# Decoder layer on one core: where the exponential's scale comes from, which engine empties the value banks, and when a pair's row maxima are turned

## The chip, the cores and the metric

One core of one Trainium2 chip runs the whole program. Time is the device time of one launch in microseconds (us); the kernel before took 2984.65 us, median of 3 runs (2984.0 to 2987.18). The engines are named as in the profile: PE (TensorE, matmuls and transposes), DVE (VectorE), ACT (ScalarE), POOL (GpSimd) and SP (here only a queue of DMAs). PSUM is one tensor, `bank`, of eight banks of 128 x 512 f32; nearly everything in SBUF is cut out of one tensor, `arena`, so these two names stand in most rows of the trace.

## The reference, cut to what matters

A decoder layer with three residual blocks: an attention in which every intermediate is quantised to 8 bits by a power-of-two scale of the whole tensor, a cross attention, and a feed-forward block. Only the first one is touched by the change:

```python
def _pot_scale(x):
    m = jnp.maximum(jnp.max(jnp.abs(x)), 1e-08)
    return jnp.exp2(jnp.ceil(jnp.log2(m / INT8_MAX)))
def fq_floor(x):
    s = _pot_scale(x)
    return jnp.clip(jnp.floor(x / s), -128.0, INT8_MAX) * s
...
dots = jnp.einsum('bhnd,bhmd->bhnm', q, k) * temp      # 8 batches, 16 heads, 512 x 512
dots = fq_floor(dots)
attn = jax.nn.softmax(dots, axis=-1)
attn = fq_floor(attn)
out = jnp.einsum('bhnm,bhmd->bhnd', attn, v)           # 64 columns for each head
out = fq_floor(fq_floor(out) @ fq_round(w_out))
```

Since a scale depends on the largest element of the whole tensor, the work falls into stages with a barrier of all engines between them: a tensor's peak must be known before its first element can be quantised.

## The kernel before, in words

Every stage goes over 8 batches (`batches`, `through`: a loop over pairs of batches, `through` with the first and last one written out). Two stages matter here.

**The score stage** (between `barrier(..., 5)` and `barrier(..., 6)`, from about 716 to 1089 us of the span). For each of 128 heads (8 batches x 16) PE makes four score tiles of 128 x 512 (L921). DVE (`quantise`, L1745) turns each tile into int8 in `dq8` and takes the maximum of every row into `ymax`. ACT (`sums`, L1314) makes `Exp(scale * dq8 + bias)` of each tile with a row sum as accumulator; the value itself goes to a dump, only the sum is kept. The bias, minus the row's maximum, comes from `pair_max`, once for a pair of heads: a cast of eight columns to int8 (L1731) and a product with a factor (L1734). `pair_max` is called in two steps, behind the first and second tile of the next pair, so that another tile lies between a result and what reads it. `dq8` has four slots: DVE may start a head when ACT has finished the head four before (`sum_done`). The int8 tiles go out to DRAM through SP.

**The weight stage** (from `barrier(..., 6)` to `barrier(..., 7)`, from about 1103 to 1454 us). For each head s ACT (`weigh`, L1336) makes the four Exp tiles again, now in f32, from int8 tiles loaded by SP. DVE (`floor_weights`) quantises all four in one instruction (L1803), PE transposes the sixteen 128 x 128 blocks into PSUM (L938, `weights_turned`), DVE takes them out in one instruction (`turned_out`, L1788), and PE multiplies them by the values (L949, `values_of_head`). Two heads share one 128 x 512 bank of outputs, out of banks 4 to 7. `pair_out` (L1326) copies a finished bank to SBUF, on ACT, behind the Exps of an odd head; `pair_peak` (a TENSOR_REDUCE, in the rows with the helper's line L1497) takes its peak, on DVE, behind an even head.

In both stages the scale of the Exp is `exp_scale`, a register of ACT that is loaded once, at the head of the score stage (L1306). Its bias is a column of SBUF, one number for each partition. Each engine runs its instructions in the order in which they are written; the order between engines is kept by semaphores (`dq_done`, `negm_ready`, `sum_done`, `eG_done`, `aG_done`, `aG_turned`, `aTG_done`, `pvG_mm`, `oG_evac`), which `START` fills beforehand with as many units as there are free buffers. `Chain.link` lets an engine wait for its own instruction before the next one is issued.

Of the kernel before, what the change touches and what calls it, by code (L numbers as in the profile page):

```python
# [17 lines left out]
I8, I32 = mybir.dt.int8, mybir.dt.int32  # L18
ALU = mybir.AluOpType
# [4 lines left out]
NB, T, D = 8, 512, 512  # L24
# [50 lines left out]
def decoder(nc, x, ctx_768, g_ln, b_ln, w_qkv, w_out, log_temp, Wq, bq, Wk, bk, Wv, bv, Wo, bo,  # L75
# [20 lines left out]
    with ExitStack() as ctx:  # L96
# [79 lines left out]
        def S(name):  # L176

            if name not in names:
                names[name] = sem(name)
            return names[name]  # L180
# [67 lines left out]
        def is_batch(b, n):  # L248
            return isinstance(b, int) and b == n
# [994 lines left out]
        def _(act):  # L1244
# [57 lines left out]
            barrier(act, 5)  # L1302

            exp_scale = nc.scalar.alloc_register("exp_scale")
            nc.scalar.load(exp_scale, scale[0:1, S_DOTS:S_DOTS + 1].bitcast(I32))  # L1306

            def sums(b, par):
                for h in range(H):
                    act.wait_ge(S("sum_done"), b * H + 4 + h - 1)  # L1310
                    act.wait_ge(S("negm_ready"), b * H + h + 1)
                    for t in range(NT):
                        c = NT * h + t
                        last = A(e_dump[:, NT * (h % 2) + t, :], dq8[:, h % 4, t, :], ACT.Exp, bias=negm_b[:, par, c:c + 1],  # L1314
                                 scale=exp_scale, accum_out=sum_b[:, par, c:c + 1])
                    last.then_inc(S("sum_done"), 1)
            batches(act, sums)
            act.wait_ge(S("rows_kept"), NB)
# [1 line left out]
            act.wait_ge(S("log_done"), 1)  # L1320
            A(sum_back, log_sum, ACT.Exp, scale=-1.0).then_inc(S("log_done"), 1)
            barrier(act, 6)

            def pair_out(b, p):
                act.wait_ge(S("pvG_mm"), b * H + 16 + 2 * p + 2)
                A(pair_of_o(b * PAIRS + p), bank[:, 4 + p % 4, :], ACT.Copy).then_inc(S("oG_evac"), 1)  # L1326

            def weigh(b, par):
                for s in range(H):
                    act.wait_ge(S(f"dqG_in{s % 4}"), b * 64 + 16 * (s // 4) + 16)  # L1330
                    act.wait_ge(S("aG_done"), b * (H * NT) + NT * s + NT)
                    if s == 0:
                        act.wait_ge(S("row_cols"), b + 1)
                    for t in range(NT):
                        c = NT * s + t
                        A(eG[:, s % 2, t, :], dqG[:, s % 4, t, :], ACT.Exp, bias=negm_g[:, par, c:c + 1],  # L1336
                          scale=exp_scale).then_inc(S("eG_done"), 1)
                    if s % 2 and not (is_batch(b, 0) and s < 5):
                        pair_out(b, (s - 5) // 2)
            through(act, weigh)  # L1340
            pair_out(NB, -2)
            pair_out(NB, -1)
            barrier(act, 7)

            for b in range(NB):
# [140 lines left out]
        def _(dve):  # L1486
# [235 lines left out]
                V.tensor_copy(neg_m[:, bass.ds(b * (H * NT), H * NT)], negm_b[:, par, :])  # L1722
                V.tensor_copy(row_sum[:, bass.ds(b * (H * NT), H * NT)], sum_b[:, par, :]).then_inc(S("rows_kept"), 1)

            def pair_max(b, par, p, step):

                s = 2 * p % 4
                m_pair = m8[:, s:s + 2, :].rearrange("p a b -> p (a b)")
                if step == 0:
                    dve.wait_ge(S("dq_done"), b * (H * NT) + 8 + NT * (2 * p + 2))  # L1730
                    V.tensor_copy(m_pair, ymax[:, s:s + 2, :].rearrange("p a b -> p (a b)")).then_inc(S("m_ready"), 1)  # L1731
                else:
                    dve.wait_ge(S("m_ready"), b * PAIRS + p + 1)
                    V.tensor_scalar(negm_b[:, par, 2 * NT * p:2 * NT * (p + 1)], m_pair, fac[:, NEG_SD:NEG_SD + 1], None,  # L1734
                                    ALU.mult).then_inc(S("negm_ready"), 2)

            def quantise(b, par):
                for h in range(H):
                    s = h % 4
                    dve.wait_ge(S(f"dq_stored{s}"), b * 64 + 16 * (h // 4) + 16)  # L1740
                    dve.wait_ge(S("sum_done"), b * H + h + 1)
                    for t in range(NT):
                        dve.wait_ge(S("rs_tile"), b * (H * NT) + H * NT + NT * h + t + 1)
                        hold(dve)
                        V.tensor_tensor_reduce(dq8[:, s, t, :], bank[:, 4 * (h % 2) + t, :], floor_row,  # L1745
                                               fac[:, C_DOTS:C_DOTS + 1], -3.0e38, ALU.add, ALU.max,
                                               accum_out=ymax[:, s, t:t + 1]).then_inc(S("dq_done"), 1)
                        if h % 2 == 0 and t in (0, 1) and not (is_batch(b, 0) and h == 0):
                            if h:
                                pair_max(b, par, h // 2 - 1, t)  # L1750
                            else:
                                pair_max(b - 1, 1 - par, PAIRS - 1, t)
                    if h == 5 and not is_batch(b, 0):
                        keep_rows(b - 1, 1 - par)
            dve.wait_ge(S("part_sized"), NB)
            link(amax(peak[:, S_WFC:S_WPROJ + 1], w_peak[:, :].rearrange("p (w n) -> p w n", w=2)))
            dve.sem_inc(peak_ready, 1)
            through(dve, quantise)
            for step in (0, 1):
                pair_max(NB - 1, 1, PAIRS - 1, step)  # L1760
            dve.wait_ge(apeak_ready, 6)
            both = slice(S_WFC, S_WPROJ + 1)
            link(V.tensor_scalar(scale[:, both], apeak[:, both], 1.0 / 127, None, ALU.mult))
# [21 lines left out]
            def turned_out(b, h):  # L1785
# [3 lines left out]
                                PT[h % 2].rearrange("p a b -> p (a b)"), -129.0, None, ALU.add  # L1789
                                ).then_inc(S("aTG_done"), 1)  # L1790

            def pair_peak(b, p):
                dve.wait_ge(S("oG_evac"), b * PAIRS + 4 + p + 1)
                amax(stats[:, bass.ds(b * PAIRS + p, 1)], pair_of_o(b * PAIRS + p)).then_inc(S("oG_peak"), 1)

            def floor_weights(b, par):
                for s in range(H):
                    if s == 0:
                        dve.wait_ge(S("row_cols"), b + 1)
                    if not (is_batch(b, 0) and s < 2):  # L1800
                        dve.wait_ge(S("aG_turned"), b * H + s - 1)
                    dve.wait_ge(S("eG_done"), b * (H * NT) + 16 + NT * s + NT)
                    V.tensor_scalar(aG[:, s % 2].rearrange("p t j -> p (t j)"), eG[:, s % 2].rearrange("p t j -> p (t j)"),  # L1803
                                    iv(S_ATTN), 128.5 + 2.0 ** -16, ALU.mult, ALU.add).then_inc(S("aG_done"), NT)
                    if s == H // 2 and not is_batch(b, NB - 1):
                        row_factors(b + 1, 1 - par)
                    if not (is_batch(b, 0) and s < 1):
                        turned_out(b, s - 1)
                    if s % 2 == 0 and not (is_batch(b, 0) and s < 6):
                        pair_peak(b, (s - 6) // 2)  # L1810
            row_factors(0, 0)
            through(dve, floor_weights)
            turned_out(NB, -1)
            pair_peak(NB, -3)
            pair_peak(NB, -2)
            pair_peak(NB, -1)
            dve.wait_ge(S("oG_peak"), NB * PAIRS)
            link(amax(peak[:, S_O:S_O + 1], stats[:, 0:NB * PAIRS]))
# [312 lines left out]
```

## Time and profile before

| | |
|---|---|
| median of 3 runs | 2984.65 us |
| the profiled execution's own time | 2987.18 us |
| its span, first to last instruction | 2985.1 us |
| mean granted TensorE clock | 0.911 |
| PE busy | 2651.1 us (89%) |
| DVE busy | 2412.4 us (81%) |
| ACT busy | 1425.0 us (48%) |
| POOL busy | 159.8 us (5%) |

The shares are averages over stages that have different limits. In the page's 40 slices (74.6 us each) DVE and ACT both show a 9 in most slices from the 11th to the 14th (the score stage) and from the 16th to the 19th (the weight stage); PE's clock digit is 5 in the first of these stretches and 9 in the second. A start of an instruction before the end of the one ahead of it on the same engine is common in the timeline: instructions overlap at their ends, so what an engine can do in a given time is read from start to start, and not from the duration.

### The profile page before, as it was taken

How to read it: one execution, taken by the hardware profiler on the slowest of the kernel's cores; microseconds unless marked ns; L12 is line 12 of the kernel's file. 1: busy time of each engine (PE TensorE's matmuls, PEld its weight loads, DVE VectorE, ACT ScalarE, POOL GpSimd, SP SyncE). 2: the span in 40 equal slices, each digit the busy share in tenths (PEclk: the TensorE clock that was granted, in tenths of full speed). 3: DMA queues.
4: the chain of work that ended last, by engine and by line, in shares of the span. 5: the costliest groups of instructions: out<-in, count | busy, mean ns of one | idle time of the engine just before them, and what ended most of it. 6: DMA issues, size and time to landing. Idle time of an engine off the chain costs nothing.

```text
span 2985.1 us, 44263 instructions
## 1 busy us (share of the span) xinstructions
PE 2651.1 (89%) x13112; PEld 1024.9 (34%) x13160; DVE 2412.4 (81%) x4174; ACT 1425.0 (48%) x2488; POOL 159.8 (5%) x146
## 2 busy tenths in 40 slices
PE   7999989995888847777769799999999999999997
PEld 4544432221111114444335222222223444444443
DVE  5988859999999979999889588889897845555554
ACT  3330033332999989999523155555555321112211
POOL 0000033330000000000000000111110000000000
PEclk9999999995555559999979899999999999999999
DMA  8563212223434433443216634433446500000000
GB/s 316 183 215 143 97 64 99 98 92 117 141 137 138 138 109 114 124 126 113 71 42 197 150 85 116 108 100 106 114 150 233 205 18 29 29 29 28 28 29 29
DMA packets 197740, 332.80 MB, mean 111 GB/s; under 512 B 32504, under 2 KB 118520, under 8 KB 187248
## 3 DMA queue, kind: packets, MB, share of 16 engines
q1 hardware_dynamic: 193312, 314.51, 32.8%
q10 hardware_dynamic: 4304, 16.78, 1.4%
q8 instruction: 60, 0.98, 0.1%
q14 instruction: 64, 0.52, 0.1%
HBM read 200.70 MB, written 130.51 MB: 111 GB/s over the span
## 4 chain that ended last, share of the span: by engine, by line
PE 52%; issue 25%; DVE 18%; DMA 2%; ACT 2%; DVEq 1%; SPq 0%; ACTq 0%; POOLq 0%; POOL 0%
PE bank L1057 8%; PE bank L1224 7%; PE bank L1213 7%; DVE stats L1497 5%; PE bank L1013 4%; DVE arena L1788 4%; PE bank L1021 4%; PE bank L997 4%; PE bank L1111 3%; DVE arena L1803 3%; PE bank L834 1%; PE bank L841 1%; PE bank L1029 1%; PE bank L972 1%; PE bank L861 1%
## 5 line engine op out<-in xcount | busy, mean ns | idle before, releaser
L1497 DVE TENSOR_REDUCE stats<-bank 128x1024 f32 (+1 forms) x352 | 406.4, 1219 | 45.6 <-PE bank L898 27.5
L1314 ACT ACTIVATE arena<-arena 128x512 bf16<-128x512 int8 x512 | 361.7, 753 | 53.9 <-DVE arena L1734 53.9
L1745 DVE CUSTOM_DVE_ANT_0 arena<-bank,arena,fac 128x512 int8<-128x512 f32 x512 | 355.4, 760 | 6.6 <-PE bank L921 4.9
L921 PE MATMUL bank<-arena 64*128 64x512 bf16 x512 | 306.1, 604 | 61.4 <-DVE arena L1745 18.1
L1903 DVE TENSOR_REDUCE arena<-bank 128x2 f32<-128x1024 f32 x256 | 312.6, 1224 | 54.7 <-PE bank L1013 39.2
L1404 ACT ACTIVATE arena<-bank 128x1024 f32<-128x1024 f32 x256 | 248.1, 1023 | 189.6 <-PE bank L1029 189.6
L1336 ACT ACTIVATE arena<-arena 128x512 f32<-128x512 int8 x512 | 328.6, 845 | 10.9 <-DMA arena<-dq_scr 10.9
L1473 ACT ACTIVATE arena<-bank,bf_s,fac 128x512 f32<-128x512 f32 x128 | 99.7, 779 | 458.5 <-PE bank L1216 458.5
L1299 ACT ACTIVATE arena<-bank,floor_c,fac 128x1024 int8<-128x1024 f32 x96 | 115.7, 1205 | 344.1 <-PE bank L861 293.5
L1057 PE MATMUL bank<-arena 128*32 128x512 f32 x2048 | 270.0, 604 | 0.0
L2072 DVE TENSOR_SCALAR arena<-arena 128x512 f16<-128x512 f32 x128 | 54.7, 427 | 253.1 <-ACT arena L1473 253.1
L861 PE MATMUL bank<-arena 128*128 128x512 bf16 x989 | 241.5, 384 | 14.8 <-DMA arena<-hq_scr 7.3
L1224 PE MATMUL bank<-arena 128*128 128x512 f16 x1024 | 242.0, 379 | 1.2 <-DVE arena L2073 0.8
L1213 PE MATMUL bank<-arena 128*128 128x512 f16 x1024 | 241.9, 379 | 0.0
L938 PE MATMUL bank<-identb,arena 128*128 128x128 bf16 x2048 | 138.2, 221 | 84.1 <-DVE arena L1803 79.4
L1013 PE MATMUL bank<-arena 128*128 128x512 f16 x512 | 157.6, 391 | 21.2 <-DMA arena<-half_scr 13.1
L1803 DVE TENSOR_SCALAR arena<-arena,inv 128x2048 bf16<-128x2048 f32 x128 | 164.2, 1283 | 13.0 <-ACT arena L1336 10.3
L1929 DVE TENSOR_SCALAR arena<-arena 128x1024 f32<-128x1024 f32 (+1 forms) x192 | 167.4, 872 | 5.0 <-ACT arena L1404 5.0
L938 PEld LDWEIGHTS bank<-identb,arena 128*128 128x128 bf16 x2048 | 116.0, 98 | 145.4 <-DVE arena L1803 108.4
L921 PEld LDWEIGHTS bank<-arena 64*128 64x128 bf16 x512 | 51.4, 101 | 316.1 <-DVE arena L1745 305.7
L1788 DVE TENSOR_SCALAR arena<-bank 128x2048 bf16<-128x2048 bf16 x128 | 156.0, 1219 | 0.0
L1021 PE MATMUL bank<-arena 128*128 128x512 f16 x512 | 155.3, 387 | 0.5 <-ACT arena L1404 0.2
(208 smaller groups left out, 3520.6 us busy)
## 6 DMA issues: line engine op xcount, KB each, us to landing
dq_scr<-arena SPq DMA_DIRECT2D x128, 256.0 KB, 2.0
arena<-dq_scr SPq DMA_DIRECT2D x128, 256.0 KB, 2.6
arena<-half_scr SPq DMA_DIRECT2D x256, 128.0 KB, 2.8
qkv_scr<-arena SPq DMA_DIRECT2D x8, 3072.0 KB, 9.7
arena<-in_x SPq DMA_DIRECT2D x16, 1024.0 KB, 8.2
half_scr<-arena SPq DMA_DIRECT2D x32, 512.0 KB, 3.9
arena<-qkv_scr SPq DMA_DIRECT2D x128, 128.0 KB, 2.3
x_scr<-arena SPq DMA_DIRECT2D x16, 1024.0 KB, 5.7
```

The source lines that it names most:

```text
L921: return mm(dst, qE[r, h // 2, P * t:P * t + P], kE[r, h // 2, :], start=True, stop=True)
L1013: last = mm(bank[:, at + t % 2, :], Qs[:, r, hs, P * t:P * t + P], Ks[:, r, hs, :], start=True, stop=True)
L1021: mm(bank[:, 2 + g, :], Ks[:, r, g, P * c:P * c + P], Qs[:, r, g, :], start=True, stop=False)
L1057: last = mm(bank[XD * g:XD * g + XD, 7 if k < 2 else 6, :], w, eT[:, par, g, c, :], start=c == 0, stop=c == NT - 1)
L1213: mm(dst, Wf[:, k, P * s:P * s + P], xx[:, par, k, :], start=k == 0 and n == 0, stop=False)
L1224: mm(bank[:, t, :], gg[:, f % 3, P * t:P * t + P], Wp[:, f, :], start=f == 0 and n == 0, stop=False)
L1314: last = A(e_dump[:, NT * (h % 2) + t, :], dq8[:, h % 4, t, :], ACT.Exp, bias=negm_b[:, par, c:c + 1], scale=exp_scale, accum_out=sum_b[:, ...
L1336: A(eG[:, s % 2, t, :], dqG[:, s % 4, t, :], ACT.Exp, bias=negm_g[:, par, c:c + 1], scale=exp_scale).then_inc(S("eG_done"), 1)
L1497: return V.tensor_reduce(dst, src, ax, ALU.max, apply_absolute_value=True)
L1745: V.tensor_tensor_reduce(dq8[:, s, t, :], bank[:, 4 * (h % 2) + t, :], floor_row, fac[:, C_DOTS:C_DOTS + 1], -3.0e38, ALU.add, ALU.max, ac ...
L1788: V.tensor_scalar(aTG[:, h % 2].rearrange("p a b -> p (a b)"), PT[h % 2].rearrange("p a b -> p (a b)"), -129.0, None, ALU.add).then_inc(S( ...
L1903: V.tensor_reduce(mxX[:, mp, hs, 2 * u:2 * u + 2], bank[:, at:at + 2, :], AX.X, ALU.max).then_inc(S("sX_red"), 1)
```

## The change

Three edits. The scale of both Exps is read from a column of SBUF, `scale[:, S_DOTS:S_DOTS + 1]`, and the register and its load are gone. `pair_max` is gone; what its two steps did stands behind the fourth tile of an odd head, and each of the two instructions waits for the one before it. `pair_out` is run by DVE and not by ACT, behind `turned_out` of an odd head, and one pair earlier than it was; `pair_peak` is one pair earlier too.

```diff
@@ scalar engine @@
-            exp_scale = nc.scalar.alloc_register("exp_scale")
-            nc.scalar.load(exp_scale, scale[0:1, S_DOTS:S_DOTS + 1].bitcast(I32))
-
             def sums(b, par):
 ...
                         last = A(e_dump[:, NT * (h % 2) + t, :], dq8[:, h % 4, t, :], ACT.Exp, bias=negm_b[:, par, c:c + 1],
-                                 scale=exp_scale, accum_out=sum_b[:, par, c:c + 1])
+                                 scale=scale[:, S_DOTS:S_DOTS + 1], accum_out=sum_b[:, par, c:c + 1])
 ...
-            def pair_out(b, p):
-                act.wait_ge(S("pvG_mm"), b * H + 16 + 2 * p + 2)
-                A(pair_of_o(b * PAIRS + p), bank[:, 4 + p % 4, :], ACT.Copy).then_inc(S("oG_evac"), 1)
 ...
                         A(eG[:, s % 2, t, :], dqG[:, s % 4, t, :], ACT.Exp, bias=negm_g[:, par, c:c + 1],
-                          scale=exp_scale).then_inc(S("eG_done"), 1)
-                    if s % 2 and not (is_batch(b, 0) and s < 5):
-                        pair_out(b, (s - 5) // 2)
+                          scale=scale[:, S_DOTS:S_DOTS + 1]).then_inc(S("eG_done"), 1)
             through(act, weigh)
-            pair_out(NB, -2)
-            pair_out(NB, -1)
@@ vector engine @@
-            def pair_max(b, par, p, step):
 ...
             def quantise(b, par):
+                ch = Chain(dve, S("chF"), H // 2, b)
                 for h in range(H):
 ...
-                        if h % 2 == 0 and t in (0, 1) and not (is_batch(b, 0) and h == 0):
-                            if h:
-                                pair_max(b, par, h // 2 - 1, t)
-                            else:
-                                pair_max(b - 1, 1 - par, PAIRS - 1, t)
+                    if h % 2:
+                        dve.wait_ge(S("dq_done"), b * (H * NT) + 8 + NT * h + NT)
+                        m_pair = m8[:, s - 1:s + 1, :].rearrange("p a b -> p (a b)")
+                        ch.link(V.tensor_copy(m_pair, ymax[:, s - 1:s + 1, :].rearrange("p a b -> p (a b)")))
+                        V.tensor_scalar(negm_b[:, par, NT * (h - 1):NT * (h + 1)], m_pair, fac[:, NEG_SD:NEG_SD + 1], None,
+                                        ALU.mult).then_inc(S("negm_ready"), 2)
 ...
             through(dve, quantise)
-            for step in (0, 1):
-                pair_max(NB - 1, 1, PAIRS - 1, step)
 ...
+            def pair_out(b, p):
+                dve.wait_ge(S("pvG_mm"), b * H + 16 + 2 * p + 2)
+                V.tensor_copy(pair_of_o(b * PAIRS + p), bank[:, 4 + p % 4, :]).then_inc(S("oG_evac"), 1)
 ...
                         turned_out(b, s - 1)
-                    if s % 2 == 0 and not (is_batch(b, 0) and s < 6):
-                        pair_peak(b, (s - 6) // 2)
+                    if s % 2 and not (is_batch(b, 0) and s < 3):
+                        pair_out(b, (s - 3) // 2)
+                    if s % 2 == 0 and not (is_batch(b, 0) and s < 4):
+                        pair_peak(b, (s - 4) // 2)
             row_factors(0, 0)
             through(dve, floor_weights)
             turned_out(NB, -1)
-            pair_peak(NB, -3)
             pair_peak(NB, -2)
+            pair_out(NB, -1)
             pair_peak(NB, -1)
```

On DVE, in the score stage of the kernel before, at the seam between two pairs (the ISA rows are a score tile and the reading of its maximum, CAST and TENSOR_SCALAR are `pair_max`):

```order
L1745 ISA arena<-bank,arena,fac 128x512
L1745 ISA arena 128x1
L1731 CAST arena<-arena 128x8
L1745 ISA arena<-bank,arena,fac 128x512
L1745 ISA arena 128x1
L1734 TENSOR_SCALAR arena<-arena,fac 128x8
L1745 ISA arena<-bank,arena,fac 128x512
```

The same place in the changed kernel (L1723 is the score tile there):

```order
L1723 ISA arena<-bank,arena,fac 128x512
L1723 ISA arena 128x1
L1729 CAST arena<-arena 128x8
L1730 TENSOR_SCALAR arena<-arena,fac 128x8
L1723 ISA arena<-bank,arena,fac 128x512
L1723 ISA arena 128x1
```

The cast moved from behind the first tile of the next pair to behind the last tile of its own, and the product stands right behind it.

On DVE, in the weight stage of the kernel before, an even step and the odd one after it (L1803 quantises, L1788 takes the transposed blocks out, the TENSOR_REDUCE is `pair_peak`):

```order
L1803 TENSOR_SCALAR arena<-arena,inv 128x2048
L1787 REGISTER_ALU
L1788 TENSOR_SCALAR arena<-bank 128x2048
L1793 REGISTER_ALU
L1497 ISA
L1497 TENSOR_REDUCE stats<-arena 128x1
L1802 REGISTER_ALU
L1803 TENSOR_SCALAR arena<-arena,inv 128x2048
L1787 REGISTER_ALU
L1788 TENSOR_SCALAR arena<-bank 128x2048
```

The same two steps in the changed kernel (L1785, L1766 and L1486 are their lines there, L1772 is `pair_out`):

```order
L1785 TENSOR_SCALAR arena<-arena,inv 128x2048
L1766 TENSOR_SCALAR arena<-bank 128x2048
L1775 REGISTER_ALU
L1486 ISA
L1486 TENSOR_REDUCE stats<-arena 128x1
L1784 REGISTER_ALU
L1785 TENSOR_SCALAR arena<-arena,inv 128x2048
L1765 REGISTER_ALU
L1766 TENSOR_SCALAR arena<-bank 128x2048
L1771 REGISTER_ALU
L1772 ISA
L1772 COPY arena<-bank 128x512
```

The copy of a bank has come in behind the odd step, where ACT's list has eight Exps in a row now and no copy. PE's list is the same in both kernels.

## Rows read from the trace of the kernel before

**Rows 1.** Busy time by stretch: stretch, length, each engine, PE's granted clock, DMA share, GB/s.
```profile
720.00:1080.00 360.00, 303.57 (x503) 50.48 (x502) 356.76 (x1159) 352.97 (x999) 0.00 (x0) 0.50 0.40 137
1150.00:1400.00 250.00, 194.12 (x1860) 116.16 (x1857) 247.68 (x239) 249.72 (x419) 0.00 (x0) 1.00 0.40 123
```

**Rows 2.** Waits of ACT in the score stage: waiting and awaited line, total, times, longest.
```profile
ACT arena L1314 <- DVE arena L1734: 53.9, 3, 52.2
```

**Rows 3.** Timeline (start, duration, engine, line, operation): first tile, first Exp, last Exp.
```profile
718.28 0.75 DVE L1745 CUSTOM_DVE_ANT_0 arena<-bank,arena,fac 128x512 int8<-128x512 f32 x1 [3.35 <-PE bank L921]
...
725.33 0.72 ACT L1314 ACTIVATE arena<-arena 128x512 bf16<-128x512 int8 x1 [52.17 <-DVE arena L1734]
...
1088.14 0.78 ACT L1314 ACTIVATE arena<-arena 128x512 bf16<-128x512 int8 x1
```

**Rows 4.** Timeline of the score stage: DVE over one pair, then at the stage's end.
```profile
860.92 0.75 DVE L1745 CUSTOM_DVE_ANT_0 arena<-bank,arena,fac 128x512 int8<-128x512 f32 x1
...
862.46 0.75 DVE L1745 CUSTOM_DVE_ANT_0 arena<-bank,arena,fac 128x512 int8<-128x512 f32 x1
...
863.13 0.75 DVE L1745 CUSTOM_DVE_ANT_0 arena<-bank,arena,fac 128x512 int8<-128x512 f32 x1
...
866.56 0.75 DVE L1745 CUSTOM_DVE_ANT_0 arena<-bank,arena,fac 128x512 int8<-128x512 f32 x1
...
1080.64 0.09 DVE L1745 DVE_READ_ACCUMULATOR2_ANT arena<- 128x1 f32 x1
...
1081.19 0.16 DVE L1763 TENSOR_SCALAR scale<-apeak 128x2 f32<-128x2 f32 x1
```

**Rows 5.** Timeline of the weight stage over one pair of heads: ACT, DVE and PE.
```profile
1269.95 5.09 ACT L1336 ACTIVATE arena<-arena 128x512 f32<-128x512 int8 x8
1270.23 1.28 DVE L1803 TENSOR_SCALAR arena<-arena,inv 128x2048 bf16<-128x2048 f32 x1
...
1272.70 1.29 DVE L1803 TENSOR_SCALAR arena<-arena,inv 128x2048 bf16<-128x2048 f32 x1
...
1273.90 1.22 DVE L1788 TENSOR_SCALAR arena<-bank 128x2048 bf16<-128x2048 bf16 x1
...
1274.85 0.68 ACT L1326 ACTIVATE arena<-bank 128x512 f32 x1
1275.03 0.68 DVE L1497 TENSOR_REDUCE stats<-arena  x1
...
1275.26 1.02 PE L949 MATMUL bank<-arena 128*64 128x512 bf16 x4 [0.15 <-DVE arena L1788]
...
1275.62 1.28 DVE L1803 TENSOR_SCALAR arena<-arena,inv 128x2048 bf16<-128x2048 f32 x1
```

**Rows 6.** Single lines of ACT (count, min/median/max ns), and one answer of the timeline.
```profile
L1280 ACT ACTIVATE arena<-bank,arena x32: 687/688/697, 38.2 to 212.7; 128x512 f32<-128x512 f32 x32
L1259 ACT ACTIVATE arena<-bank,bet,gam x32: 768/778/786, 35.5 to 194.1; 128x512 f32<-128x512 f32 x32
...
35.49 2.79 ACT L1259 ACTIVATE arena<-bank,bet,gam 128x512 f32<-128x512 f32 x4 [1.21 <-PE bank L810]
...
L1336 ACT ACTIVATE arena<-arena x512: 708/817/1038, 1103.6 to 1446.4; 128x512 f32<-128x512 int8 x171
```

**Rows 7.** Groups of DVE by line and form: count, busy us, mean ns, idle before.
```profile
L2072 DVE TENSOR_SCALAR arena<-arena 128x512 f16<-128x512 f32 x128 | 54.7, 427 | 253.1 <-ACT arena L1473 253.1
L2052 DVE TENSOR_SCALAR arena<-bank 128x512 f16<-128x512 f32 x8 | 5.5, 692 | 17.0 <-PE bank L1200 17.0
```

**Rows 8.** Timeline: the weight stage's first quantising, and its end on DVE.
```profile
1106.26 1.28 DVE L1803 TENSOR_SCALAR arena<-arena,inv 128x2048 bf16<-128x2048 f32 x1 [8.20 <-ACT arena L1336]
...
1449.28 2.47 DVE L1788 TENSOR_SCALAR arena<-bank 128x2048 bf16<-128x2048 bf16 x2
...
1453.59 0.69 DVE L1497 TENSOR_REDUCE stats<-arena 128x1 f32<-128x512 f32 x1 [0.65 <-ACT arena L1326]
```

**Rows 9.** Timeline of PE near the weight stage's start: sixteen transposes at the low clock.
```profile
1110.03 1.69 PE L938 MATMUL bank<-identb,arena 128*128 128x128 bf16 x16 [0.52 <-DVE arena L1803]
```

More of the change, by code:

```diff
@@ L1723, in keep_rows @@
                 V.tensor_copy(row_sum[:, bass.ds(b * (H * NT), H * NT)], sum_b[:, par, :]).then_inc(S("rows_kept"), 1)
-            def pair_max(b, par, p, step):
[L1727 to L1731, printed above, removed]
-                else:
-                    dve.wait_ge(S("m_ready"), b * PAIRS + p + 1)
-                    V.tensor_scalar(negm_b[:, par, 2 * NT * p:2 * NT * (p + 1)], m_pair, fac[:, NEG_SD:NEG_SD + 1], None,
-                                    ALU.mult).then_inc(S("negm_ready"), 2)
             def quantise(b, par):
+                ch = Chain(dve, S("chF"), H // 2, b)
                 for h in range(H):
@@ L1747, in quantise @@
                                                accum_out=ymax[:, s, t:t + 1]).then_inc(S("dq_done"), 1)
-                        if h % 2 == 0 and t in (0, 1) and not (is_batch(b, 0) and h == 0):
-                            if h:
-                                pair_max(b, par, h // 2 - 1, t)
-                            else:
-                                pair_max(b - 1, 1 - par, PAIRS - 1, t)
+                    if h % 2:
[4 more added lines that the diff above has]
+                                        ALU.mult).then_inc(S("negm_ready"), 2)
                     if h == 5 and not is_batch(b, 0):
                         keep_rows(b - 1, 1 - par)
+                ch.end()
             dve.wait_ge(S("part_sized"), NB)
```

## The prediction, as it was put on record before the changed kernel ran

> **What bounds the kernel now.** I read the busy table by stretch first, then the waits of the engines that are full there, then the timeline over one pair of heads, always from start to start. In the score stage DVE is busy 356.8 of 360 us and ACT 353.0 of 360; in the weight stage DVE 247.7 and ACT 249.7 of 250 [rows 1]. Two engines are full in both stages, PE is not, and all three edits touch these two. So a price on either engine may reach the end, and what counts is which of the two is the slower in each stage.
>
> Score stage, ACT: after its first wait (52.2 us, which is the stage before it) it waits 53.9 - 52.2 = 1.7 us in all [rows 2]. From its first to its last Exp it takes 1088.14 - 725.33 = 362.8 us for 511 intervals [rows 3], so (362.8 - 1.7) / 511 = 0.707 us from one Exp to the next (the reading of the accumulator is in it), 5.65 us for a pair. DVE takes 866.56 - 860.92 = 5.64 us for a pair [rows 4]. They are level.
>
> Weight stage: ACT takes 1274.85 - 1269.95 = 4.90 us for eight Exps (0.6125 each), and with the copy of the bank the pair is the 5.39 us that DVE shows from 1270.23 to 1275.62; the copy holds ACT for the other 0.49 us [rows 5]. DVE's own steps in that pair are 1.20 us from a quantising to the taking out of the transposed blocks (1272.70 to 1273.90), 1.13 us from there to the next instruction (1275.03), and 0.59 us for the peak (to 1275.62) [rows 5]: 2 x 1.20 + 2 x 1.13 + 0.59 = 5.25 us. So ACT sets 5.39, and DVE has 0.14 us left for a pair. PE ran at its full clock there (granted 1.00) and was busy 194 of 250 us [rows 1].
>
> **The change, part by part.**
>
> *Scale from a column (512 + 512 Exps).* The trace has no Exp with two pointers. It has the same instruction of ACT with one and with two: with a bias column only, L1280, 688 ns; with bias and scale columns, L1259, 778 ns [rows 6]. A second pointer costs 90 ns of duration. Whether it costs them from start to start too: four of L1259 back to back take 2.79 us, so (2.79 - 0.78) / 3 = 0.67 us apart, 0.11 less than the duration, an overlap no larger than what other instructions have here (DVE's 1.22 us starts its successor after 1.13) [rows 5, 6]. So 0.09 us for each Exp. Ends: nothing, if it runs beside the accumulator's reading or if the register costs as much; 0.10, if the overlap is lost. Below nothing I exclude nearly wholly, since the shortest Exps with a register, 708 ns, are within 20 ns of the instruction with one pointer [rows 6]: the register carries no price that could be given back. The register's load stood in ACT's wait of 52.2 us [rows 2] and is worth nothing.
>
> *Score stage.* ACT: 0.707 + 0.09 = 0.797 us, 6.37 us for a pair. DVE: a tile takes 863.13 - 862.46 = 0.67 us, eight 5.38, so cast and product cost 5.64 - 5.38 = 0.26 us for a pair while tiles lie between them. The stage's end shows them chained, with no tile between: from the accumulator's reading at 1080.64 to the instruction behind the product at 1081.19, 0.55 us [rows 4]. DVE's pair grows by 0.29 to 5.93 us. If all of the 0.55 came on top it would be 6.19. Both are below ACT's 6.37, so the added waits are hidden by ACT, and behind them on DVE stand only tiles that ACT doesn't need for a pair. If ACT's price were nothing, this cover would be gone, and they would cost 5.93 - 5.65 = 0.28 us for each of 64 pairs. The first Exp starts earlier: eight tiles from 718.28 end at 723.65, plus 0.55 and the product's end is 724.3, where it was 725.33. The last Exp starts at 724.3 + 511 x 0.797 = 1131.6 instead of 1088.14 [rows 3]: **+43 us**. The 1.7 us of waits are gone in that, since DVE is four slots ahead of a slower ACT.
>
> *Bank copies on DVE (64).* No row shows a copy of an f32 bank by DVE. The nearest: L2052, 128 x 512 f32 from PSUM, 692 ns; the same operation and size out of SBUF, L2072, 427 ns [rows 7]. The copy reads PSUM, so I take 0.69, less the usual 0.08 to 0.09 of overlap 0.61 us; the lower end is 0.43 - 0.09 = 0.34. The Trainium skill ("VectorE: DVE Perf Modes", Why PSUM operands drop a tier) says that with a PSUM operand f32 runs at one element a cycle, since PSUM has only one read port for this engine; by it the lower end falls away. L2052 against L2072 agrees, but both write f16, and the copy writes f32.
>
> *Weight stage.* ACT loses 0.49 us and gains 8 x 0.09: 8 x 0.7025 = 5.62 us. DVE: 5.25 + 0.61 = 5.86 us. DVE sets the pace, and ACT's longer Exps are hidden but for 0.24 us. The copy waits for the values of head s - 2; behind it are the next quantising and everything that ACT and PE wait for. PE starts these values at 1275.26 and is done at 1276.28; the copy's turn comes at 1275.62 + 1.20 + 1.13 = 1277.95 [rows 5], so it waits for nothing. The banks are four deep, so a later copy doesn't hold PE. The peaks come one pair earlier, in the same number. Time of the stage: the first quantising moves by 4 x 0.09 to 1106.62 [rows 8]; until DVE has both a copy and a peak to do, ACT sets the pace, three steps of 4 x 0.7025 = 2.81, so the fourth is at 1115.05; then 125 steps of 5.86 / 2 = 2.93 us end with the last taking out at 1481.3. Before, it started at 1449.28 + 2.47 - 1.22 = 1450.53 [rows 8]: **+31 us**. The tail behind it (values, copy, peak; 3.06 us before, to 1453.59) is the same chain with DVE in ACT's place.
>
> Sum: 43 + 31 = 74 us. Nothing else moves; PE's and SP's lists are the same. The profiled execution took 2987.18 us and would become 3061; it lies 2.5 us above the median of the runs, so the forecast is 2984.65 + 74 = **3059 us**, slower by 2.5%. Its own range is 3049 to 3070: 0.10 for the pointer adds 5, 0.08 takes 5 off, and 0.05 us on the copy is 3.
>
> **The rivals.**
>
> *The pointer costs no more than the register.* For it: the register's Exps in the weight stage have a median of 817 ns, not 708 [rows 6], which might be the register. Against it: they are 0.6125 apart whatever their duration. Then ACT stays at 5.65, DVE's chain decides the score stage: 718.28 + 64 x 5.93 = 1097.8 for the last pair's bias, and seven Exps later, 4.95, the last starts at 1102.8: +15. The weight stage starts 1.4 us sooner than above: +30. 3030 us.
>
> *DVE copies a bank as fast as SBUF.* DVE's pair is 5.25 + 0.34 = 5.59, ACT's 5.62 takes over: 1103.6 + 512 x 0.7025 against 1446.4 for the last Exp [rows 6], +17. With +43, 3045 us. The Trainium skill ("ScalarE: Activation LUTs", Rules for kernel authors) sends such element work to VectorE because it is faster for an element there; no bank copy in this trace shows that. For this rival speaks only that the copy neither converts nor computes; against it is L2052.
>
> *PE drops to its low clock in the weight stage.* It has the same work in 5.86 us instead of 5.39, and in the score stage, where it waits for DVE, it is at 0.50 throughout [rows 1]. At the low clock the sixteen transposes take 1.69 us [rows 9] and the four value matmuls twice 1.02 less their fixed part, about 1.7: 3.4 us a head against 2.93, 128 x 0.44 = 56 more, 3115 us. Against it: the clock was 1.00 for 250 us at 78% busy, and 72% is not far from it.
>
> *Not slower.* ACT and DVE may be slowing each other at the memories, and lose that when ACT no longer reads PSUM and rests between heads. Place: DVE's 256 large instructions of the weight stage, 1.20 and 1.13 us apart. To pay for 74 us each must start its successor 0.29 us sooner; at 0.33, 2975 us. For it: ACT's Exps grow from 708 to 1038 ns within one stage [rows 6]. Against it: their distance does not grow with them.
>
> **How the numbers follow.** Forecast 0.85, free pointer 0.05, fast copy 0.05, low clock 0.03, not slower 0.02 (half of it faster, half within 0.2%, which is about what runs of this kernel can tell from no change). The range is 3035 to 3074: it holds the forecast with its margins and the fast copy, and leaves out the free pointer and the low clock. Faster 0.01, same 0.01, slower 0.98.
>
> **What would show it.** Score stage: Exps 0.80 us apart, DVE waiting for ACT about 0.4 us a pair, last Exp 406 us behind the first. Weight stage: DVE busy without a gap, 5.86 us a pair, its COPY at 0.69 us, ACT waiting about 0.2 us a pair for DVE. Wrong would be the pointer's price if Exps stay 0.71 apart, and the copy's if ACT is full in the weight stage; a granted clock under 1.00 after 1115 would mean the third rival.

## The result

The changed kernel takes 3065.3 us, median of 4 runs (3062.53 to 3066.28), against 2984.32 us for the kernel before, timed beside it (2982.88 to 2987.18): a ratio of 1.0269, 95% interval 1.0251 to 1.0286. That is 81 us slower; 74 were forecast (3059 us), with a range of 3035 to 3074. Timed again in a later series it took 3065.26 us, ratio 1.0265 (1.0251 to 1.0279). The profiled execution took 3064.36 us, 77.2 more than the profiled one before.

The head of the page after, with the busy times and three of the lines of slices (76.6 us each now):

```profile
span 3062.6 us, 44241 instructions
PE 2652.0 (87%) x13112; PEld 1025.9 (33%) x13160; DVE 2462.7 (80%) x4238; ACT 1495.8 (49%) x2424; POOL 159.1 (5%) x146
...
DVE  5979869999988979999988588988888755455554
ACT  3320043335999989999822235555556322121121
PEclk9999999995555559999988989999999999999999
```

PE's busy time is the same within a microsecond, ACT has 71 us more and DVE 50 more. ACT still shows a 9 from the 11th to the 14th slice, where DVE has an 8 in two of them now; from the 16th to the 19th both show a 9. By stretch, the columns as in [rows 1]:

```profile
720.00:1080.00 360.00, 272.10 (x451) 45.48 (x450) 331.68 (x1025) 355.54 (x891) 0.00 (x0) 0.50 0.37 124
1190.00:1440.00 250.00, 178.57 (x1713) 107.03 (x1711) 250.00 (x262) 247.80 (x343) 0.00 (x0) 1.00 0.35 110
```

In the score stage ACT is full but for the time before its first Exp and 2.8 us of later waits. DVE is busy 331.7 of 360 us, but the rest is not room for more work. The kernel with the early maxima alone, in which ACT waits for DVE in every pair, has the same in the same stretch:

```profile
720.00:1080.00 360.00, 272.42 (x452) 45.62 (x451) 332.29 (x1029) 322.90 (x899) 0.00 (x0) 0.50 0.37 125
```

So DVE's idle time here lies at the seams and in its loop, and waits for ACT have next to no part in it: the two engines are close in this stage still, as the experiments show. In the weight stage DVE is full to the last hundredth. PE's clock is where it was: 0.50 in the one stage, 1.00 in the other.

The score stage in the changed kernel's timeline, ACT. These rows answer to [rows 3]; L1311 is its Exp:

```profile
721.69 0.81 ACT L1311 ACTIVATE arena<-arena,scale 128x512 bf16<-128x512 int8 x1 [51.52 <-DVE arena L1730]
...
860.40 0.80 ACT L1311 ACTIVATE arena<-arena,scale 128x512 bf16<-128x512 int8 x1
...
866.77 0.80 ACT L1311 ACTIVATE arena<-arena,scale 128x512 bf16<-128x512 int8 x1
...
1131.99 0.81 ACT L1311 ACTIVATE arena<-arena,scale 128x512 bf16<-128x512 int8 x1
```

Eight Exps take 866.77 - 860.40 = 6.37 us. From first to last Exp it is 410.3 us, where it was 362.8.

The weight stage, DVE over one pair of heads, to be read against [rows 5] (L1785 quantises, L1766 takes the transposed blocks out, L1772 is the bank copy, L1486 the peak):

```profile
1340.47 1.27 DVE L1785 TENSOR_SCALAR arena<-arena,inv 128x2048 bf16<-128x2048 f32 x1
1341.66 1.21 DVE L1766 TENSOR_SCALAR arena<-bank 128x2048 bf16<-128x2048 bf16 x1
1342.79 0.67 DVE L1772 COPY arena<-bank 128x512 f32 x1
1343.39 1.27 DVE L1785 TENSOR_SCALAR arena<-arena,inv 128x2048 bf16<-128x2048 f32 x1
1344.58 1.21 DVE L1766 TENSOR_SCALAR arena<-bank 128x2048 bf16<-128x2048 bf16 x1
1345.72 0.67 DVE L1486 TENSOR_REDUCE stats<-arena  x1
1346.31 1.27 DVE L1785 TENSOR_SCALAR arena<-arena,inv 128x2048 bf16<-128x2048 f32 x1
```

A pair takes 1346.31 - 1340.47 = 5.84 us. The copy holds DVE from 1342.79 to 1343.39, 0.60 us, and nothing else in the pair has changed its length.

From the profiled executions the sum is: first score tile to last Exp of the score stage 416.3 us against 369.9, +46.5; from there to the first Exp of the weight stage 15.4 in both; from that Exp to the last peak 380.7 against 350.0, +30.6. That is 77.1 of the 77.5 us of span. The stages ahead took 2.6 us less and those behind 3.0 more in these two executions, which is within what one execution differs from the next: from the last quantising of the weight stage to the end of the span, thirteen profiled executions of the kernels compared here take between 1537.0 and 1544.2 us, though the edits touch at most the first few instructions of that time. The 81 of the medians against 77 is of that kind too: the execution profiled before was the slowest of its four.

### The profile page after: what moved, and what is told of

Its sections match the earlier page's. It is cut to its first block, busy times and chain, and to the rows that moved or that the text cites. A ratio compares the mean times of both kernels' runs of the same rounds, so it can differ in the third digit from the quotient of the medians.

```text
span 3062.6 us, 44241 instructions
## 1 busy us (share of the span) xinstructions
PE 2652.0 (87%) x13112; PEld 1025.9 (33%) x13160; DVE 2462.7 (80%) x4238; ACT 1495.8 (49%) x2424; POOL 159.1 (5%) x146
## 4 chain that ended last, share of the span: by engine, by line
PE 50%; issue 30%; DVE 15%; ACT 2%; DMA 1%; DVEq 1%; SPq 0%; ACTq 0%; POOLq 0%; POOL 0%
PE bank L1057 8%; PE bank L1224 7%; PE bank L1213 7%; DVE stats L1486 6%; PE bank L1013 4%; PE bank L1021 4%; PE bank L997 4%; PE bank L1111 3%; DVE arena L1785 2%; PE bank L834 1%; PE bank L841 1%; PE bank L1029 1%; ACT arena L1329 1%; PE bank L972 1%; PE bank L861 1%
## 5 line engine op out<-in xcount | busy, mean ns | idle before, releaser
L1486 DVE TENSOR_REDUCE stats<-bank 128x1024 f32 (+1 forms) x352 | 405.9, 1215 | 44.1 <-PE bank L898 26.8
L1311 ACT ACTIVATE arena<-arena,scale 128x512 bf16<-128x512 int8 x512 | 408.1, 802 | 54.3 <-DVE arena L1730 54.3
L1329 ACT ACTIVATE arena<-arena,scale 128x512 f32<-128x512 int8 x512 | 370.3, 802 | 13.3 <-DMA arena<-dq_scr 11.3
L1723 DVE CUSTOM_DVE_ANT_0 arena<-bank,arena,fac 128x512 int8<-128x512 f32 x512 | 349.5, 746 | 23.0 <-PE bank L921 10.3
L1785 DVE TENSOR_SCALAR arena<-arena,inv 128x2048 bf16<-128x2048 f32 x128 | 162.9, 1273 | 10.8 <-ACT arena L1329 10.8
L1766 DVE TENSOR_SCALAR arena<-bank 128x2048 bf16<-128x2048 bf16 x128 | 155.2, 1212 | 0.0
```

The costliest lines, as they stand in the source:

```text
L1486: return V.tensor_reduce(dst, src, ax, ALU.max, apply_absolute_value=True)
```

## The experiments

Each length below is from the kernel's own profiled execution: *score*, from the first to the last Exp of the score stage; *weight*, from the first to the last of DVE's 128 quantising instructions.

| kernel | median us | score | weight |
|---|---|---|---|
| before | 2984.3 | 362.8 | 341.8 |
| changed | 3065.3 | 410.3 | 371.5 |
| pointer alone | 3077.6 | 407.7 | 387.5 |
| bank copies on DVE alone | 3013.8 | 362.3 | 370.4 |
| early maxima alone | 3026.8 | 405.1 | 341.5 |
| changed, without the pointer | 3058.1 | 405.2 | 370.4 |
| changed, copies on ACT | 3079.7 | 410.4 | 387.5 |
| changed, maxima deferred | 3061.4 | 408.0 | 371.5 |
| early maxima alone, DVE's loop written out | 3011.0 | 388.8 | 341.7 |
| changed, DVE's loop written out | 3063.6 | 407.3 | 371.5 |
| before, DVE's loop written out | 2982.1 | 360.1 | 341.5 |
| the same, one copy in eight on DVE | 2981.8 | 360.1 | 339.5 |

The kernel before was timed beside each series of runs: 2985.5, 2985.4 and 2986.1 us in the later ones. A difference from it in the text is taken from the one of the same series.

The first theory is that of the prediction: in each stage the slower of ACT and DVE sets the pace, and what the other one gains or loses doesn't count. Its rival is that each edit has a price of its own and the 81 us are their sum.

**The pointer alone.**

```diff
-            exp_scale = nc.scalar.alloc_register("exp_scale")
-            nc.scalar.load(exp_scale, scale[0:1, S_DOTS:S_DOTS + 1].bitcast(I32))
...
-                                 scale=exp_scale, accum_out=sum_b[:, par, c:c + 1])
+                                 scale=scale[:, S_DOTS:S_DOTS + 1], accum_out=sum_b[:, par, c:c + 1])
...
-                          scale=exp_scale).then_inc(S("eG_done"), 1)
+                          scale=scale[:, S_DOTS:S_DOTS + 1]).then_inc(S("eG_done"), 1)
```

> The kernel before with only the scale of both Exps read from a column. Theory of rates (each stage runs at the pace of the slower of ACT and DVE): score stage ACT 8 x 0.797 = 6.37 us a pair against DVE's 5.64, +46 us; weight stage ACT 8 x 0.7025 + 0.49 for the bank copy = 6.11 us a pair instead of 5.39, +46 us; together +92, about 3076 us, which is more than all three edits together cost (81). Rival, theory of separate prices (each edit adds its own cost to a sum of 81): with some 30 for the copy and some for the maxima this edit has at most 50, 3034 us. Second rival (a register costs as much as a pointer): no change, 2984 us.

3077.62 us, ratio 1.0306 (1.0289 to 1.0324), +92 as the theory of rates has it. One of the three edits costs more than all three: a sum of prices can't be right. Its timeline of ACT in the weight stage, one pair, against [rows 5]:

```profile
1352.67 0.72 ACT L1324 ACTIVATE arena<-bank 128x512 f32 x1
1353.15 5.88 ACT L1334 ACTIVATE arena<-arena,scale 128x512 f32<-128x512 int8 x8
1358.79 0.72 ACT L1324 ACTIVATE arena<-bank 128x512 f32 x1
```

From copy to copy 6.12 us, where it was 5.39: eight Exps of 0.705 (1353.15 to 1358.79) and 0.48 for the copy.

**The bank copies alone.** The lines with - stand in ACT's `weigh`, those with + in DVE's `floor_weights`; `pair_peak` goes one pair earlier with them, as in the changed kernel.

```diff
-                    if s % 2 and not (is_batch(b, 0) and s < 5):
-                        pair_out(b, (s - 5) // 2)
...
+                    if s % 2 and not (is_batch(b, 0) and s < 3):
+                        pair_out(b, (s - 3) // 2)
```

> The kernel before with only the bank copies moved to DVE. Both theories: weight stage DVE-bound at 2 x 1.20 + 2 x 1.13 + 0.59 + 0.60 = 5.85 us a pair instead of 5.39, +29 us, 3013 us; score stage unchanged. If a copy of a bank cost DVE as little as one out of SBUF (0.34), +13 us, 2997 us.

3013.77 us, ratio 1.0093 (1.0076 to 1.0109): +28.3 against +29, and the weight stage is within 1.1 us of that of the changed kernel (370.4 and 371.5). So with the copies on DVE the pointer costs the weight stage only its slower start.

**The early maxima alone.**

```diff
-                        if h % 2 == 0 and t in (0, 1) and not (is_batch(b, 0) and h == 0):
...
+                    if h % 2:
+                        dve.wait_ge(S("dq_done"), b * (H * NT) + 8 + NT * h + NT)
...
+                        ch.link(V.tensor_copy(m_pair, ymax[:, s - 1:s + 1, :].rearrange("p a b -> p (a b)")))
+                        V.tensor_scalar(negm_b[:, par, NT * (h - 1):NT * (h + 1)], m_pair, fac[:, NEG_SD:NEG_SD + 1], None,
...
```

> The kernel before with only the pair's maxima turned right behind the pair, each instruction waiting for the one before. With a register ACT takes 5.65 us a pair, so the cover of ACT is gone: DVE takes 8 x 0.67 plus the seam. The changed kernel's trace shows 0.69 us from the last accumulator reading to the next tile, 6.06 us a pair: +26 us, 3010 us. By the 0.55 us that the kernel before shows at the stage's end: 5.93, +18 us, 3002 us. Rival (the waits are hidden by the four slots between DVE and ACT): no change.

3026.82 us, ratio 1.0135 (1.0118 to 1.0152): +41, where the theory gave +26. The direction was right and the size was not. Its waits in the score stage (waiting and awaited line, total, times, longest), and its two longest stops of DVE in the timeline:

```profile
ACT arena L1314 <- DVE arena L1741: 89.2, 64, 51.1
...
868.23 0.75 DVE L1734 CUSTOM_DVE_ANT_0 arena<-bank,arena,fac 128x512 int8<-128x512 f32 x1 [3.87 <-ACT arena L1314]
...
972.37 0.75 DVE L1734 CUSTOM_DVE_ANT_0 arena<-bank,arena,fac 128x512 int8<-128x512 f32 x1 [3.82 <-ACT arena L1314]
```

ACT waits for the product of each of the 64 pairs, 38.1 us beyond its first wait; [rows 2] has 1.7. And DVE stands still for 3.8 to 3.9 us twice, 104 us apart, which is two batches here, the length of a round of its loop. The name of ACT behind it is only what the profile infers: ACT's own next Exp waits 4 us for DVE there.

**The changed kernel without the pointer.** `exp_scale` is back, the rest stays.

> The changed kernel with the scale in a register again; copies on DVE and early maxima stay. Rates: score stage DVE-bound at 6.06 us a pair, +26; weight stage DVE-bound at 5.85, +29; together +55, 3039 us. Separate prices: 81 less what the pointer alone costs in the first run (if that is 92, this would have to be below the kernel before). If the pointer's price is hidden in the weight stage, that stage is as long here as in the changed kernel, within 2 us.

3058.07 us, ratio 1.024 (1.0223 to 1.0257): +73, where 55 were expected. The excess of the maxima alone is here too: its score stage is 405.2 us long, that of the maxima alone 405.1. The part on the weight stage held: 370.4 against 371.5 us. Taking the pointer out of the changed kernel is worth 7 us by the medians, which are of two series, and 5.1 + 1.1 us in the two stages; putting it into the kernel before costs 92. And DVE's own pace in the score stage, 405.2 us, is only 2.5 us short of what ACT needs with a pointer (407.7 us in the kernel with the pointer alone): in the changed kernel the two are level there again.

**The changed kernel with the copies on ACT.** `pair_out` and its place are those of the kernel before, and `pair_peak` is one pair later again.

> The changed kernel with the bank copies back on ACT (and peaks one pair later, as before). Rates: the score stage is that of the changed kernel; in the weight stage ACT takes 8 x 0.7025 + 0.49 = 6.11 us a pair against DVE's 5.86 in the changed kernel, +15 us on its 3065: 3080 us. So moving the copies would be worth 15 us once the Exps carry a pointer, though alone it costs 28. Separate prices: 28 less than the changed kernel, 3037 us.

3079.68 us, ratio 1.0315 (1.03 to 1.0331): 14.4 above the changed kernel timed beside it, 15 were expected. With a pointer in each Exp the copies are better off on DVE; with a register they are better off on ACT (28 us).

**The changed kernel with deferred maxima.** `pair_max` and its two steps are back.

> The changed kernel with only the maxima as before (deferred, two steps); pointer and copies stay. Theory: ACT's 6.37 us a pair covers DVE's seam, so only what reaches ACT at DVE's loop boundaries is saved: the changed kernel shows ACT waiting 2.8 us there, before 1.7; with DVE ahead of ACT both should be near nothing: 2 to 3 us less than the changed kernel, 3062 us. Separate prices: 41 less (the maxima alone cost 41), 3024 us.

3061.35 us against 3065.26 for the changed kernel timed beside it, 3.9 less, where 2 to 3 were expected and 41 by separate prices. The score stage is 408.0 us against 410.3. The single times of the two overlap (3059.37 to 3064.22 and 3062.49 to 3067.73), so this rests on the trace more than on the medians. ACT's waits in the score stage, this kernel first, then the changed one:

```profile
ACT arena L1311 <- DVE arena L1723: 53.1, 3, 52.6
```
```profile
ACT arena L1311 <- DVE arena L1730: 54.3, 3, 51.5
```

0.5 us against 2.8 beyond the first wait. DVE's seam, which costs 41 us when ACT is fast, costs 2 to 4 when ACT is slow.

**Where the 15 us of the early maxima come from.** The theory was now: a chained wait at the end of a loop's round keeps DVE's sequencer from going back in time, and this costs the two long stops. The edit writes DVE's score stage out for all eight batches, on top of the early maxima alone:

```diff
-            through(dve, quantise)
+            for b in range(NB):
+                quantise(b, b % 2)
```

> The kernel with the early maxima alone (3026.8 us) and DVE's score stage written out for all eight batches, with no loop. Theory: its two idle stretches of 3.9 us stand where DVE's loop goes back (the same place shows 1.5 to 1.7 us in the kernel before), because the waits of the chained pair keep DVE from taking the branch ahead of time; without the loop they go, 8 us less, 3019 us, and ACT's waits fall from 38 to about 30 us. Rival (they are waits for ACT or for DMAs of that batch boundary): no change, 3027 us, with idle stretches of the same size at the same places.

3010.97 us, ratio 1.0086 (1.007 to 1.0101): 15.8 less, twice what was expected, and the +26 that the plain sum of pairs gave. ACT's waits beyond its first are 21.8 us, where 30 were expected and 38.1 stood before. DVE no longer stands still for more than 0.5 us anywhere in the stage, so the rival (waits for ACT or for DMAs) is out. Two products in a row of this kernel, and the same two of the one with the loop:

```profile
770.60 0.23 DVE L1741 TENSOR_SCALAR arena<-arena,fac 128x8 f32<-128x8 int8 x1
776.66 0.23 DVE L1741 TENSOR_SCALAR arena<-arena,fac 128x8 f32<-128x8 int8 x1
```
```profile
782.32 0.23 DVE L1741 TENSOR_SCALAR arena<-arena,fac 128x8 f32<-128x8 int8 x1
788.89 0.23 DVE L1741 TENSOR_SCALAR arena<-arena,fac 128x8 f32<-128x8 int8 x1
```

Without a loop the pair is 6.06 us here, and 6.09 on average over the stage ((388.8 - 5) / 63; seven Exps after the last product are the 5). With it the two shown are 6.57 apart, and the average is 6.35, (405.1 - 5) / 63; in the first batch of that kernel, which stands ahead of the loop with a constant batch number, the products at 751.49 and 757.55 are 6.06 apart too. So about half of the 15.8 us were the long stops (2 x 3.9) and the other half small ones in the pairs of the loop. Both go when the batch number is no longer a register of DVE.
**The same in the changed kernel.**

> The changed kernel with DVE's score stage written out for eight batches. Theory: DVE's two idle stretches of 3.9 us at its loop's end go, and with them the 2.8 us that ACT waits there; everything else is ACT's pace: 3 us less, 3062 us. Rival (the loop costs the same 16 us as it did with the maxima alone): 3049 us.

3063.62 us (3059.03 to 3065.56), ratio 1.0256 (1.024 to 1.0271). Against 3065.3 this is within the noise; the score stage shows it, 407.3 us against 410.3, and ACT's wait is its first one alone:

```profile
ACT arena L1311 <- DVE arena L1730: 51.1, 1, 51.1
```

So the 16 us of the loop are covered by ACT in the changed kernel but for 3, and the rival's 3049 us is out.

**The same in the kernel before.**

> The kernel before with DVE's score stage written out. Theory: only the 1.7 us that ACT waits at the loop's end go, 2984 us (before: 2985.4), within noise. Rival: register work costs DVE time in every pair of the loop, also without chained waits; then more, up to 10 us.

2982.05 us against 2986.11 for the kernel before in that series, ratio 0.9986 (0.9977 to 0.9995). The score stage is 360.1 us against 362.8, and ACT no longer waits there after its first Exp. The gain is 4 us in the medians (1.5 to 6.9 by the interval) and 2.7 in the stage, of which 1.7 are ACT's waits; the rival's cost in every pair would be at most the remaining 1.0. With this edit the kernel is slightly faster than both kernels compared here.

**One bank copy in eight on DVE.** On top of that; ACT and DVE each wait for the other's copy ahead of it, so that the count of emptied banks stays in order:

```diff
+                    if s == 11:
+                        dve.wait_ge(S("oG_evac"), b * PAIRS + 4 + 3)
+                        dve.wait_ge(S("pvG_mm"), b * H + 16 + 8)
+                        V.tensor_copy(pair_of_o(b * PAIRS + 3), bank[:, 7, :]).then_inc(S("oG_evac"), 1)
```

> The same, and in the weight stage one bank copy of eight on DVE, the other seven on ACT. Rates: ACT 5.39 - 0.49/8 = 5.33 us a pair, DVE 5.25 + 0.60/8 = 5.33: level, 64 x 0.06 = 4 us less than the run before it, 2980 us. Rival (a lump of 0.6 us on DVE is not evened out by two buffers, or the new waits between ACT and DVE cost as much): no gain.

2981.8 us, ratio 0.999 (0.9981 to 0.9999): no different from the run ahead of it (2982.05). The weight stage is 339.5 us against 341.5, so 2 us of the expected 4 are there, and the medians can't show them. In its timeline DVE has not a moment left:

```profile
1258.34 1.27 DVE L1806 TENSOR_SCALAR arena<-arena,inv 128x2048 bf16<-128x2048 f32 x1
1260.66 0.68 DVE L1815 COPY arena<-bank 128x512 f32 x1
1261.26 1.27 DVE L1806 TENSOR_SCALAR arena<-arena,inv 128x2048 bf16<-128x2048 f32 x1
1264.18 1.27 DVE L1806 TENSOR_SCALAR arena<-arena,inv 128x2048 bf16<-128x2048 f32 x1
1266.51 1.27 DVE L1806 TENSOR_SCALAR arena<-arena,inv 128x2048 bf16<-128x2048 f32 x1
```

Two heads without a copy take 1266.51 - 1261.26 = 5.25 us, the sum of DVE's own steps. The weight stage was 0.14 us a pair from that before; by these rates there is next to nothing more to win by moving copies.

## Why the prediction was right, and where it was not

- *The two engines are level in both stages, and the slower one decides.* Right. It is what makes the pointer worth 92 us alone and 7 us beside the other two edits.
- *The pointer costs 0.09 us an Exp from start to start.* Right: 0.796 against 0.707 in the score stage, 0.705 against 0.6125 in the weight stage. The instructions that it was read from, L1280 and L1259 [rows 6], work on PSUM and with another function. The rival by which a pointer costs no more than a register is out.
- *A bank copy holds DVE for 0.61 us.* Right: 0.60, with 675 ns of duration as the median of 64. The rival of the fast copy is out. The Trainium skill ("VectorE: DVE Perf Modes", Why PSUM operands drop a tier) gave one element a cycle for f32 out of PSUM, and the trace agrees: 0.67 us where the conversion out of SBUF took 0.43 [rows 7]. The same copy held ACT for 0.48 to 0.49 us, so for this copy DVE is not the faster engine.
- *Weight stage, +31.* Right: +30.6, with DVE at 5.84 us a pair for 5.86. The copy waited once for PE, 0.6 us, at the stage's very end.
- *Score stage, +43.* The step that failed is the one that let the 1.7 us of waits go "since DVE is four slots ahead of a slower ACT". They did not go, they grew: ACT waits 2.8 us after its first Exp, and from first to last Exp it took 410.3 us where 511 x 0.797 = 407.3 were forecast (the 406 in the list of signs does not fit that sum). With the first Exp 1.0 us earlier, as forecast, that is +46.5 instead of +43. DVE's stop at the loop's end grew from 1.7 to 3.9 us, longer than the lead it has over ACT, as the run with the loop written out shows (407.3 us, no such wait). The changed kernel's timeline has the lead: the last product of DVE ahead of each stop, the first Exp that it releases, the stop, and ACT's wait behind it.

```profile
865.50 0.23 DVE L1730 TENSOR_SCALAR arena<-arena,fac 128x8 f32<-128x8 int8 x1
868.37 0.80 ACT L1311 ACTIVATE arena<-arena,scale 128x512 bf16<-128x512 int8 x1
869.58 0.75 DVE L1723 CUSTOM_DVE_ANT_0 arena<-bank,arena,fac 128x512 int8<-128x512 f32 x1 [3.86 <-issue]
875.62 0.81 ACT L1311 ACTIVATE arena<-arena,scale 128x512 bf16<-128x512 int8 x1 [0.78 <-DVE arena L1730]
...
969.65 0.23 DVE L1730 TENSOR_SCALAR arena<-arena,fac 128x8 f32<-128x8 int8 x1
971.29 0.80 ACT L1311 ACTIVATE arena<-arena,scale 128x512 bf16<-128x512 int8 x1
973.70 0.75 DVE L1723 CUSTOM_DVE_ANT_0 arena<-bank,arena,fac 128x512 int8<-128x512 f32 x1 [3.81 <-issue]
979.74 0.81 ACT L1311 ACTIVATE arena<-arena,scale 128x512 bf16<-128x512 int8 x1 [1.98 <-DVE arena L1730]
```

Ahead of the first stop the product is done 2.6 us before ACT needs it (865.73 and 868.37), ahead of the second only 1.4 (969.88 and 971.29). Between the two stops DVE's products are 6.14 to 6.59 us apart, 6.29 on average, hardly less than ACT's 6.37, so the lead grows back slowly, and the second stop costs ACT more than the first.
- *The added waits are hidden by ACT.* Right, but by luck in its margin: 5.93 or 6.19 us a pair were set against 6.37, while DVE alone needs 6.35 on average over the stage, the stops of its loop included. The sign "DVE waiting for ACT about 0.4 us a pair" missed: DVE is idle 0.47 us a pair (30.1 us from its first to its last tile), but not for ACT, since it is idle for 28.9 us in the kernel with the maxima alone, where ACT is the faster one.
- *The seam costs DVE 0.29 us a pair.* Mis-sized: it is 6.06 - 5.64 = 0.42 us (0.48 against the 5.58 us that most pairs take before). The row that it was read from has a small instruction behind the product and not a score tile, and a tile starts 0.29 us behind the product's start where that one started 0.14 behind. It was hidden in the changed kernel. Had its cover been gone, the forecast of 0.28 us for each of 64 pairs, 18 us, would have been far off: the run with the maxima alone took 41. So the rival that leaned on this number, 3030 us with a free pointer, was wrong in its price too; the changed kernel without the pointer took 3058.
- *PE keeps its clock.* Right: granted 1.00 with PE busy 178.6 of 250 us. The low clock of the score stage lasted until 1158.9 us, 11.6 after the weight stage's first Exp, where it had been 7.8 before; the stage's length came out all the same. The price of this rival is a little off: 3.4 less 2.93 is 0.47 us a head and not 0.44, 60 us instead of 56.
- *Not slower, because the engines slow each other.* Out, but what spoke for it had a use: see the last section.

The sum of 74 was 7 short of the medians' 81: 3 from the score stage; the other 4 lie outside both stages or in the spread of single executions, and no trace places them. The weight stage came out by its working; the size of the seam and the waits of the score stage did not, and ACT's price, the largest term there, hid most of that.

## What to carry to other kernels

Where two engines are level in a stage, the price of an edit is not a number but depends on which of them is ahead: the same pointer cost 92 us or 7, the same copies +28 or -14, the same maxima 41 or 4. Write down the start-to-start time of a round for each engine, put the edit into the right column, and take the larger one. Take the round from a run of the loop and not from the busy share: an engine at 332 of 360 us may be the one that sets the pace. On DVE a chained wait for its own result in a loop cost more than the gap that it left in straight code; if a stage is bound by that engine, put other work between the result and its reader, or write the loop out.

## What the hardware showed that was not expected

A duration is not what an instruction costs. In the kernel before an Exp of the weight stage lasts 817 ns in the median and up to 1038 [rows 6], and I held it possible that ACT was being slowed. The same line in the kernel with the copies on DVE (minimum, median, maximum in ns):

```profile
L1332 ACT ACTIVATE arena<-arena x512: 702/707/723, 1101.1 to 1471.6; 128x512 f32<-128x512 int8 x171
```

and with the pointer alone, where ACT still makes the copies:

```profile
L1334 ACT ACTIVATE arena<-arena,scale x512: 797/934/1052, 1146.2 to 1535.4; 128x512 f32<-128x512 int8 x171
```

The Exps of the weight stage grew long in all six kernels in which ACT sets the pace there, and stayed within 20 to 31 ns in the six others, in which DVE does. In the kernel before they were 0.6125 us apart all the same, at the stage's start (708 ns) and in its middle, where each lasts 0.80 us [rows 5]. In the score stage the kernel before shows 707 to 840 ns, and the kernel with the copies on DVE, whose score stage is the same code, 704 to 722, with 362.8 and 362.3 us from first to last Exp. So the long durations cost nothing; what they are made of stays open.

And at the end of its loop's round DVE stood still for 1.4 to 1.8 us in the kernels with deferred maxima and for 3.8 to 3.9 us in those with a chained pair there. Written out, both are gone.
